# Layers 0 and 3 of a four-layer cross-attention kernel: GpSimd adds two key tiles' probabilities before the denominators' matmuls, and older orders in layers 1 and 3

## The chip, the cores and the metric

The kernel runs on one core of one Trainium2 chip. The metric is device time in microseconds (us), the median of the runs shown; lower is better. Engines are named TensorE (PE in the rows, PEld for its weight loads), VectorE (DVE), ScalarE (ACT), GpSimd (POOL) and SyncE (SP, which issues the DMAs).

## The reference

Four attention layers follow one another, for 4 batches; everything is float32. With width 512 and 512 tokens:

```
x = L0(x, ctx):   LN(x) -> q; ctx -> k, v; 16 heads of 32, softmax over 512 keys; out projection; + residual; LN; MLP 512-2048-512; + residual
x = L1(x, ctx):   q of x; k, v of ctx; 32 query heads of 16 on 8 key heads; scores + mask(512 x 512); softmax; out projection; + residual; LN
x = L2(x, ctx):   q of x; LN(ctx) -> k, v; 16 heads of 32; softmax over 512 keys; x + tanh(gate) * out projection
x = L3(ctx, x):   q of x; keys and values of [ctx, x], 1024 of them, some masked; 16 heads of 32; out projection; + residual; RMS norm; MLP; + residual
```

For each head the softmax is exp(score - row maximum), summed over the keys for the denominator, and multiplied with V for the numerator.

## The kernel before

One loop over the batches (`Fori`, four rounds) holds all four layers; at the end of a round all semaphores are cleared and all engines meet (lines 1144 to 1146). The order of the work is one list, `STEPS`, made by `layer_steps` before anything is issued; each engine walks through it and issues its own part of each step, in that order. So the list is also each engine's queue, and semaphores join the engines.

**Units.** The heads of layers 0, 2 and 3 are worked through in four units of four heads, layer 1's in eight. The keys come in tiles of 128: four in layers 0 to 2, eight in layer 3. A group (u, kt) is one unit and one key tile; layer 0 has 16 groups, layer 3 has 32, layer 1 has 32.

**Scores and probabilities.** For a group TensorE makes two "score" steps of two heads each (L807, transposed: keys in the partitions), in two halves of the score banks, one group ahead of their use. ScalarE takes the exponential into `pt` (L950, 128x1024 each), a ring of four places, two groups deep. The row maximum, with its sign turned, is already in the score product as two extra rows of `qs`, so nothing is subtracted.

**Numerators and denominators.** For each group TensorE multiplies `pt` with V into the bank `num` (L848, four heads side by side, 32 columns of the array each, in eight instructions) and with ones into the bank `den` (L850, the same shape), summed over the unit's key tiles. At the unit's end ("heads") ScalarE copies `num` to `at` (L962), VectorE transposes `den`, inverts it and transposes it back (L1103, L1116, L1120), and GpSimd multiplies both (L658). Layer 1 has V and ones in one product (L827).

**Maxima.** The maxima need the scores in the other orientation: TensorE makes them again (L770 ahead of the layer's groups, L779 between them) and VectorE reduces them (L1061, L1078; in layer 1 with the mask, L1075). Those between the groups are the `fill`; they go through two banks, `ring`. When a unit's maxima are there, "maxT" transposes them (L790), and SyncE copies them into `qs` by DMA (L607). Within a group the fill's steps are dealt out like this (lines 162 to 166):

```
steps += part[0:1] + ahead[0:1] + part[1:2] + ahead[1:2] + part[2:3]
steps += ([("pv_half", n, u, kt)] if n != 1 else []) + [("pv", n, u, kt)]
if kt == L.kt - 1:
    steps.append(("heads", n, u))
steps += part[3:]
```

In layer 3 a written plan deals them: the maxima of unit 2 in groups 3 to 13, those of unit 3 in groups 15 to 22, and the two projections of unit 3's keys in groups 7 and 11. A projection is 3.7 us of TensorE (L682); ScalarE copies it twice (L940, L944), GpSimd takes the difference (L646), and SyncE stacks the parts by DMA (L600).

**Waits around the change.** ScalarE's exponential waits until the place of `pt` four steps back has been read (`PV_OF`). The first numerators of a unit wait until the last unit's `num` and `den` have been read out. The output projection ("o", L862) needs all units' heads, the last one only in its seventh and eighth instruction.

Of the kernel before, what the change touches and what calls it, by code (L numbers as in the profile page):

```python
# [32 lines left out]
P = 128  # L33
B, S, D = 4, 512, 512
NT = S // P
# [7 lines left out]
PTB = 4  # L43
RING = 2
AHEAD = 2

# [52 lines left out]
def layer_steps(L):  # L99
# [29 lines left out]
    elif n == 1:  # L129
        done = 12  # L130
        steps = [("maskT", 0), ("maskT", 1)] + [("xT", 1, "x", c) for c in range(NC)] + [q(0), ("maskT", 2), ("maskT", 3)]
        steps += in_parts([q(1)] + [v(t, 3) for t in range(NT)], early(done), 8)
    elif n == 2:
        done = 16
        steps = [("aT", c) for c in range(NC)] + [("norm", 1, "out"), k(0), v(0), v(1)]
        steps += [("xT", 2, "x", c) for c in range(NC)]
        steps += in_parts([q(0), k(1), v(2), q(1), v(3), k(2), q(2), k(3), q(3)], early(done), 16)
    else:
        done = 32
        steps = [k(0)] + [("xT", 3, "x", c) for c in range(NC)]  # L140
        steps += in_parts([q(0), k(0, 1), q(1), v(4), k(1), v(5), k(1, 1), q(2), v(6), k(2), q(3), v(7), k(2, 1)], early(done), 18)
# [14 lines left out]
    for g, (u, kt) in enumerate(groups):  # L156
# [65 lines left out]
def build(nc, A, out):  # L222
# [10 lines left out]
    with ctx:  # L233
# [93 lines left out]
        maskT_high = sem("maskT_high")  # L327
        exp_done, pv_done = sem("exp_done"), sem("pv_done")
        down_done = sem("down_done")
        mlp_done = sem("mlp_done")  # L330

        N_NORM = order(("norm",))
        N_QK = order(("q", "k"))
        N_PV = order(("pv",))
        N_MLP = {s: NT * i for s, i in order(("mlp_out",)).items()}
# [5 lines left out]

        PV_OF = []
        for _, n, u, s in SCORE_STEPS:
            PV_OF.append(N_PV[("pv", n, u, s // 2)])

# [26 lines left out]
        def last_pv(g):  # L372
            n, u = UNITS[g]
            return N_PV[("pv", n, u, LAYERS[n].kt - 1)]

# [156 lines left out]
        with nc.Fori(0, B) as b:  # L532
            block = nc.Block()
            with block:
# [101 lines left out]
                def _(pool):  # L636
                    for step in STEPS:
# [5 lines left out]
                        elif step[0] in ("q", "k"):  # L643
                            full, high = parts[step[0]]
                            pool.wait_ge(hi_done, N_QK[step])
                            nc.gpsimd.tensor_tensor(full[:, :].bitcast(F32R), full[:, :], high[:, :], ALU.subtract  # L646
                                                    ).then_inc(lo_done, 1)
                        elif step[0] == "heads" and (step[1] != 1 or step[2] % 2):
                            _, n, u = step
# [12 lines left out]
                def _(pe):  # L662
# [23 lines left out]
                    for whole in STEPS:  # L686
# [126 lines left out]
                        elif kind == "pv" and n == 1:  # L813
# [12 lines left out]
                            for j in range(4):  # L826
                                last = nc.tensor.matmul((num, den)[u % 2][32 * j:32 * j + 32, :],  # L827
                                                        vone[:, kt, u // 2, u % 2 * 32:u % 2 * 32 + 32],
                                                        pt[:, (i + j // 2) % PTB, j % 2, :],
                                                        start=kt == 0, stop=kt == L.kt - 1)  # L830
                            last.then_inc(pv_done, 1)
                        elif kind in ("pv_half", "pv"):
# [11 lines left out]
                            for j in range(4):  # L844
                                rows, p_ = slice(32 * j, 32 * j + 32), pt[:, (i + j // 2) % PTB, j % 2, :]
                                if kind == "pv_half":
# [41 lines left out]
                def _(act):  # L888
                    for step in STEPS:
# [55 lines left out]
                        elif kind == "score":  # L945
                            i = SINDEX[step]
                            act.wait_ge(score_full, i + 1)
                            if i >= PTB:
                                act.wait_ge(pv_done, PV_OF[i - PTB])
                            nc.scalar.activation(pt[:, i % PTB], score_banks[:, 2 * (i % 2):2 * (i % 2) + 2, :],  # L950
                                                 ACT.Exp, scale=L.scale).then_inc(exp_done, 1)
                        elif kind == "heads" and n == 1:
                            u = step[2]
                            if u % 2 == 0:
# [3 lines left out]
                                                     ).then_inc(values1_out, 1)  # L958
                        elif kind == "heads":
                            g = unit_at(n, step[2])  # L960
                            act.wait_ge(pv_done, last_pv(g))
                            nc.scalar.activation(at[:, step[2], :], num[:, :], ACT.Copy).then_inc(values_out, 1)  # L962
# [180 lines left out]

            for s in sems:
                nc.sync.sem_clear(s)
            nc.all_engine_barrier()
# [71 lines left out]
```

## Time and profile before

| | |
|---|---|
| median of 3 runs | 4179.82 us (4173.48 to 4180.5) |
| profiled execution | 4177.0 us; its span, first to last instruction, 4175.2 us |
| busy: PE, DVE, ACT, POOL | 3729.6, 1525.7, 1184.9, 293.5 us |
| mean granted TensorE clock | 0.955 of full speed |
| groups of L848 and L850 | 289.2 and 278.6 us of TensorE, x2048 each |

Times in a row of a timeline are counted from the span's start. A row merges instructions of one kind that follow each other ("x8"). A matmul's busy time goes to its modelled end, so that neighbours overlap a little; differences of starts are what a step takes from the engine. The four batches take about 1045 us each and look alike, so one of them is mostly shown.

### The profile page before, as it was taken

To read this page: it belongs to the slowest core of one execution; us is meant where nothing else is said; L and a number is where in the kernel's file an instruction comes from. 1 tells how busy PE (TensorE), PEld (TensorE's weight loads), DVE (VectorE), ACT (ScalarE), POOL (GpSimd) and SP (SyncE) were. 2 spreads that over 40 slices of the span, in tenths; PEclk is the share of its full clock that TensorE was granted. 3 is DMA by queue.
4 is the path that set the end of the run, shared out by engine and by line. 5 is a ranking of instruction groups with operands and counts; after the bars stand their busy time and mean duration, and the time that the engine had idled before them with its cause. 6 is when DMAs were issued, how large, how long until landed. Compare 5 with 4: busy or idle time off the path is not lost. (4 is left out here: it accounts for less than half of the span.)

```text
span 4175.2 us, 39552 instructions
## 1 busy us (share of the span) xinstructions
PE 3729.6 (89%) x14128; PEld 1791.6 (43%) x14128; DVE 1525.7 (37%) x2784; ACT 1184.9 (28%) x1404; POOL 293.5 (7%) x228
## 2 busy tenths in 40 slices
PE   6998899989899889998989988999897998989989
PEld 3444543434344554343434455434343445544434
DVE  3405543530330554353044055435304315443530
ACT  2312333331231232333123123233302312323330
POOL 3000011000100001100010000110001000011000
PEclk9999999999899899998999999999899999999999
DMA  7222154402523115340262311535025231163402
GB/s 141 66 82 40 21 89 65 74 24 93 95 62 91 32 21 91 60 75 25 86 103 62 91 32 21 101 55 84 11 98 90 72 89 23 21 107 52 81 11 101
DMA packets 153873, 275.29 MB, mean 66 GB/s; under 512 B 15584, under 2 KB 22436, under 8 KB 153656
## 3 DMA queue, kind: packets, MB, share of 16 engines
q1 hardware_dynamic: 153668, 272.55, 32.0%
q8 instruction: 130, 2.13, 0.2%
q14 instruction: 75, 0.61, 0.1%
HBM read 157.15 MB, written 4.19 MB: 39 GB/s over the span
## 5 line engine op out<-in xcount | busy, mean ns | idle before, releaser
L950 ACT ACTIVATE pt<-score_banks 128x1024 f32<-128x1024 f32 x768 | 763.8, 1023 | 956.9 <-PE score_banks L811 546.4
L682 PE MATMUL bank<-xT,w 128*128 128x512 f32 x1664 | 753.6, 599 | 36.1 <-ACT xT L923 23.2
L807 PE MATMUL score_banks<-qs,ks 99*128 99x512 f32 (+1 forms) x1280 | 445.8, 426 | 44.5 <-DMA qs<-nm_lo 27.4
L1078 DVE TENSOR_REDUCE mcol<-bank 128x1 f32<-128x512 f32 x512 | 348.3, 689 | 364.0 <-PE bank L779 358.5
L682 PEld LDWEIGHTS bank<-xT,w 128*128 128x128 f32 x1664 | 314.5, 192 | 388.1 <-issue 367.6
L880 PE MATMUL score_banks<-w,wide 128*128 128x512 f32 x1024 | 443.4, 592 | 0.0
L1075 DVE CUSTOM_DVE_ANT_0 bank<-bank,wide 128x512 f32<-128x512 f32 x416 | 286.7, 704 | 306.1 <-PE bank L779 305.6
L1061 DVE TENSOR_REDUCE mcol<-score_banks 128x2 f32<-128x1024 f32 x256 | 311.2, 1223 | 205.6 <-PE score_banks L770 188.0
L779 PE MATMUL bank<-ks,qs 97*128 97x512 f32 (+1 forms) x768 | 329.5, 449 | 61.0 <-DVE mcol L1078 30.5
L807 PEld LDWEIGHTS score_banks<-qs,ks 99*128 99x128 f32 (+1 forms) x1280 | 242.9, 197 | 182.9 <-ACT pt L950 71.3
L1140 DVE TENSOR_TENSOR score_banks<-score_banks,r_down 128x512 f32<-128x512 f32 x32 | 22.4, 700 | 800.4 <-PE score_banks L880 800.4
L880 PEld LDWEIGHTS score_banks<-w,wide 128*128 128x128 f32 x1024 | 194.6, 190 | 244.9 <-issue 244.9
L848 PE MATMUL bank<-pt,v 128*32 128x512 f32 x2048 | 289.2, 638 | 0.0
L770 PE MATMUL score_banks<-ks,qs 97*128 97x512 f32 x512 | 270.4, 610 | 11.9 <-issue 10.8
L850 PE MATMUL bank<-pt,ones 128*32 128x512 f32 x2048 | 278.6, 617 | 0.0
L779 PEld LDWEIGHTS bank<-ks,qs 97*128 97x128 f32 (+1 forms) x768 | 140.9, 193 | 302.1 <-issue 266.8
L968 ACT ACTIVATE wide<-bank,c_up 128x512 f32<-128x512 f32 x128 | 88.0, 687 | 577.6 <-PE bank L682 577.6
L862 PE MATMUL bank<-w,at 128*128 128x512 f32 x512 | 228.3, 599 | 10.9 <-POOL at L658 10.9
L810 PE MATMUL score_banks<-ks,ident_r 128*128 128x512 f32 x512 | 215.2, 420 | 0.0
L811 PE MATMUL score_banks<-ks,ident_r 128*128 128x512 f32 x512 | 214.7, 419 | 0.0
L658 POOL TENSOR_TENSOR at<-at,rden 128x512 f32<-128x512 f32 x64 | 81.4, 1271 | 1744.2 <-DVE rden L1120 1744.2
L737 PE MATMUL bank<-w,ctxT 128*128 128x512 f32 (+1 forms) x384 | 158.9, 545 | 41.9 <-ACT q_full L937 19.9
(112 smaller groups left out, 2924.1 us busy)
## 6 DMA issues: line engine op xcount, KB each, us to landing
ks<-k_high SPq DMA_DIRECT2D x136, 256.0 KB, 5.6
w<-in_up SPq DMA_DIRECT2D x32, 1024.0 KB, 5.1
w<-in_down SPq DMA_DIRECT2D x32, 1024.0 KB, 5.3
qs<-q_high SPq DMA_DIRECT2D x112, 256.0 KB, 6.9
ks<-k_full SPq DMA_DIRECT2D x72, 256.0 KB, 7.1
w<-in_v SPq DMA_DIRECT2D x17, 1024.0 KB, 5.3
w<-in_q SPq DMA_DIRECT2D x16, 1024.0 KB, 5.5
qs<-q_full SPq DMA_DIRECT2D x64, 256.0 KB, 6.5
```

What stands on the lines that cost most here:

```text
L682: last = nc.tensor.matmul(o[:, :], wt[:, c, cols[0]:cols[1]], src[:, c, :], start=(c == 0), stop=(c == NC - 1))
L770: last = nc.tensor.matmul(early_bank(e)[:, a, :], q_of(g)[0:L.row + 1, j, (t + a) * P:(t + a + 1) * P], k_of(g, h, kh)[0:L.row + 1, :], st ...
L779: nc.tensor.matmul(o[:, :], q_of(g)[0:L.row + 1, j, t * P:(t + 1) * P], k_of(g, h, kh)[0:L.row + 1, :], start=True, stop=True).then_inc(ri ...
L807: last = nc.tensor.matmul(o, k_of(g, kt // NT, kh)[0:L.row + 3, kt % NT * P:(kt % NT + 1) * P], q_of(g)[0:L.row + 3, j, :], start=True, st ...
L848: nc.tensor.matmul(num[rows, :], v_at(n, kt)[:, f0:f0 + 32], p_, start=kt == 0, stop=kt == L.kt - 1)
L850: last = nc.tensor.matmul(den[rows, :], ones[:, :], p_, start=kt == 0, stop=kt == L.kt - 1)
L862: last = nc.tensor.matmul(o[:, :], at[:, c, t * P:(t + 1) * P], wt[:, c, :], start=(c == 0), stop=(c == NC - 1))
L880: last = nc.tensor.matmul(score_banks[:, t, :], wide[:, f % 2, m, t * P:(t + 1) * P], wt[:, m, :], start=(f == 0 and m == 0), stop=(f == N ...
L950: nc.scalar.activation(pt[:, i % PTB], score_banks[:, 2 * (i % 2):2 * (i % 2) + 2, :], ACT.Exp, scale=L.scale).then_inc(exp_done, 1)
L1061: nc.vector.tensor_reduce(mcol[:, g % 2, h, 4 * j + t:4 * j + t + 2], early_bank(e), AX.X, ALU.max).then_inc(emax_done, 1)
L1075: nc.vector.tensor_tensor_reduce(bank[:, :], bank[:, :], wide[:, 0, t, :], 1.0, LOWEST, ALU.add, ALU.max, col).then_inc(free_of(step), 1)
L1078: ins = nc.vector.tensor_reduce(col, bank[:, :], AX.X, ALU.max)
```

## The change

In layers 0 and 3 (`PAIRED`) GpSimd adds the probabilities of two neighbouring key tiles into `pair_sum`, in two additions of 128x1024, one for each half of the four heads, and TensorE multiplies only that sum with ones ("den"), once in two groups. The numerators ("num") stay one for each group. The denominators of a pair come behind the numerators of the group after it; a unit's last denominators, and its "heads", come behind the next unit's first numerators. ScalarE's copy of `num` is a step of its own ("num_out"). In these layers `pt` has six places, three groups: the two further ones, and `pair_sum`, lie in `wide`, which the MLP uses later. An exponential waits for the numerators and for the sum that read its place.

In layers 1 and 3 all of a group's fill now stands ahead of its numerators; layer 3's plan ends one group earlier (groups 3 to 12 and 14 to 21). Layer 1 begins with all four mask transposes, then those of x, and its early maxima start in the eleventh part of the projections from q(0) on. The semaphores are cleared by the five engines in turn. The core of the diff:

```diff
     elif n == 1:
-        steps = [("maskT", 0), ("maskT", 1)] + [("xT", 1, "x", c) for c in range(NC)] + [q(0), ("maskT", 2), ("maskT", 3)]
-        steps += in_parts([q(1)] + [v(t, 3) for t in range(NT)], early(done), 8)
+        steps = [("maskT", c) for c in range(NC)] + [("xT", 1, "x", c) for c in range(NC)]
+        steps += in_parts([q(0), q(1)] + [v(t, 3) for t in range(NT)], early(done), 10)
...
-        for part, first, last in ((fill[:two], 3, 13), (fill[two:], 15, 22)):
+        for part, first, last in ((fill[:two], 3, 12), (fill[two:], 14, 21)):
...
-        steps += part[0:1] + ahead[0:1] + part[1:2] + ahead[1:2] + part[2:3]
-        steps += ([("pv_half", n, u, kt)] if n != 1 else []) + [("pv", n, u, kt)]
-        if kt == L.kt - 1:
-            steps.append(("heads", n, u))
-        steps += part[3:]
+        steps += part[0:1] + ahead[0:1] + part[1:2] + ahead[1:2] + (part[2:] if n in (1, 3) else part[2:3])
+        if n in PAIRED:
+            steps.append(("num", n, u, kt))
+            if kt == 0 and u:
+                steps += [("den", n, u - 1, L.kt // 2 - 1), ("heads", n, u - 1)]
+            if kt % 2 == 0 and kt:
+                steps.append(("den", n, u, kt // 2 - 1))
+            if kt == L.kt - 1:
+                steps.append(("num_out", n, u))
+        else:
+            steps += ([("pv_half", n, u, kt)] if n != 1 else []) + [("pv", n, u, kt)]
+            if kt == L.kt - 1:
+                steps.append(("heads", n, u))
+        steps += [] if n in (1, 3) else part[3:]
+    if n in PAIRED:
+        steps += [("den", n, L.units - 1, L.kt // 2 - 1), ("heads", n, L.units - 1)]
...
+        pt_wide = wide[:, 0].rearrange("p (a b) s -> p a b s", a=2)
+        pair_sum = wide[:, 1]
...
+        def wait_pt_free(eng, i):
+            _, n, u, s = SCORE_STEPS[i]
+            back = i - (PTB + 2 if n in PAIRED else PTB)
+            if back >= 0 and SCORE_STEPS[back][1] == n:
+                _, _, u, s = SCORE_STEPS[back]
+                if n in PAIRED:
+                    eng.wait_ge(num_done, N_NUM["num", n, u, s // 2])
+                    eng.wait_ge(pair_summed, 2 * N_DEN["den", n, u, s // 4] - 1 + s % 2)
+                else:
+                    eng.wait_ge(pv_done, N_PV["pv", n, u, s // 2])
...
+                        elif step[0] == "num" and step[3] % 2:                 # GpSimd
+                            d = N_DEN["den", n, u, kt // 2]
+                            first = SINDEX["score", n, u, 2 * (kt - 1)]
+                            if d > 1:
+                                pool.wait_ge(pv_done, N_PV[[s for s in STEPS if s[0] == "den"][d - 2]])
+                            for half in range(2):
+                                wait_probs(pool, first + 2 + half)
+                                nc.gpsimd.tensor_tensor(pair_sum[:, 2 * half:2 * half + 2, :], pt_of(first + half),
+                                                        pt_of(first + 2 + half), ALU.add).then_inc(pair_summed, 1)
...
+                        elif kind == "den":                                    # TensorE
+                            if pair == 0 and g:
+                                pe.wait_ge(sums_out, g)
+                            pe.wait_ge(pair_summed, 2 * N_DEN[step])
+                            for j in range(4):
+                                last = nc.tensor.matmul(den[32 * j:32 * j + 32, :], ones[:, :], pair_sum[:, j, :],
+                                                        start=pair == 0, stop=pair == L.kt // 2 - 1)
+                            last.then_inc(pv_done, 1)
...
-            for s in sems:
-                nc.sync.sem_clear(s)
+            for i, s in enumerate(sems):
+                (nc.sync, nc.vector, nc.scalar, nc.gpsimd, nc.tensor)[i % 5].sem_clear(s)
```

## Rows read from the trace of the kernel before

**Rows 1.** The page's first part: busy us (share of the span) xinstructions.

```profile
PE 3729.6 (89%) x14128; PEld 1791.6 (43%) x14128; DVE 1525.7 (37%) x2784; ACT 1184.9 (28%) x1404; POOL 293.5 (7%) x228
```

**Rows 2.** Windows, layer 0's attention loops of all batches summed: us, each engine's busy.

```profile
sum 232.60, PE 220.73 PEld 87.18 DVE 105.25 ACT 120.64 POOL 15.30; mean PE 55.18 PEld 21.79 DVE 26.31 ACT 30.16 POOL 3.83
```

**Rows 3.** The same of layer 3's attention loops.

```profile
sum 542.51, PE 500.25 PEld 201.06 DVE 200.03 ACT 257.62 POOL 25.59; mean PE 125.06 PEld 50.26 DVE 50.01 ACT 64.41 POOL 6.40
```

**Rows 4.** The same of layer 1's attention loops.

```profile
sum 746.26, PE 665.35 PEld 391.33 DVE 358.55 ACT 271.18 POOL 25.55; mean PE 166.34 PEld 97.83 DVE 89.64 ACT 67.79 POOL 6.39
```

**Rows 5.** TensorE's timeline, layer 0: start, us, line, out<-in, [idle before <-releaser].

```profile
103.51 1.06 PE L848 MATMUL bank<-pt,v 128*32 128x512 f32 x8
104.39 1.04 PE L850 MATMUL bank<-pt,ones 128*32 128x512 f32 x8
105.37 0.50 PE L779 MATMUL bank<-ks,qs 97*128 97x512 f32 x1
...
107.20 1.07 PE L848 MATMUL bank<-pt,v 128*32 128x512 f32 x8
...
112.42 1.04 PE L850 MATMUL bank<-pt,ones 128*32 128x512 f32 x8
```

**Rows 6.** TensorE's timeline, layer 3: a key projection, and a group without maxima.

```profile
805.46 3.70 PE L682 MATMUL bank<-ctxT,w 128*128 128x512 f32 x8
...
892.93 1.21 PE L807 MATMUL score_banks<-qs,ks 99*128 99x512 f32 x4
894.07 1.07 PE L848 MATMUL bank<-pt,v 128*32 128x512 f32 x8
894.95 1.04 PE L850 MATMUL bank<-pt,ones 128*32 128x512 f32 x8
895.92 1.20 PE L807 MATMUL score_banks<-qs,ks 99*128 99x512 f32 x4
```

**Rows 7.** Groups by line, GpSimd: out<-in, count | busy, mean ns | idle before.

```profile
L658 POOL TENSOR_TENSOR at<-at,rden 128x512 f32<-128x512 f32 x64 | 81.4, 1271 | 1744.2 <-DVE rden L1120 1744.2
...
L510 POOL MEMSET vone<- 128x1024 f32 x1 | 1.0, 957 | 0.1
L513 POOL TENSOR_SCALAR_AFFINE_SELECT ident<-ident 128x128 f32<-128x128 f32 x1 | 0.3, 294 | 0.2 <-POOL minus_half L511 0.2
```

**Rows 8.** VectorE's timeline at the end of layer 0's first unit.

```profile
113.53 0.72 DVE L1103 STREAM_TRANSPOSE denT<-bank 128x512 f32<-128x512 f32 x1 [1.19 <-PE bank L850]
```

**Rows 9.** GpSimd's timeline: that unit's product, and a key projection's low part.

```profile
115.43 1.27 POOL L658 TENSOR_TENSOR at<-at,rden 128x512 f32<-128x512 f32 x1 [17.05 <-DVE rden L1120]
...
810.62 1.29 POOL L646 TENSOR_TENSOR k_full<-k_full,k_high 128x512 fp32r<-128x512 f32 x1 [1.87 <-ACT k_high L944]
```

**Rows 10.** ScalarE's timeline behind the same key projection.

```profile
809.20 0.69 ACT L940 ACTIVATE k_full<-bank,c_k 128x512 f32<-128x512 f32 x1 [3.00 <-PE bank L682]
809.92 0.63 ACT L944 ACTIVATE k_high<-k_full 128x512 fp32r<-128x512 f32 x1
```

**Rows 11.** TensorE's timeline: waits in layer 1 and in layer 3.

```profile
427.69 0.47 PE L779 MATMUL bank<-ks 65*128 65x512 f32 x1 [2.16 <-DVE mcol L1075]
...
505.82 0.77 PE L779 MATMUL bank<-ks,qs 65*128 65x512 f32 x1 [2.60 <-DVE mcol L1075]
...
883.90 2.07 PE L807 MATMUL score_banks<-qs,ks 99*128 99x512 f32 x4 [3.13 <-DMA qs<-nm_lo]
885.90 1.94 PE L848 MATMUL bank<-pt,v 128*32 128x512 f32 x8
```

**Rows 12.** Windows behind two of these waits: the column before DMA is PEclk.

```profile
427.70:431.00 3.30, 3.30 (x14) 2.71 (x15) 2.01 (x6) 1.02 (x1) 0.00 (x0) 1.00 0.00 0
...
883.90:887.60 3.70, 3.70 (x12) 1.56 (x16) 0.00 (x0) 1.94 (x2) 0.00 (x0) 0.50 0.01 4
```

**Rows 13.** Instructions of SyncE at a round's end: ns min/median/max, first and last start.

```profile
L1145 SPq EVENT_SEMAPHORE_RANGE_CLEAR  x172: 25/25/49, 1052.7 to 4174.4; - x172
...
L1146 SPq DRAIN  x4: 7/7/7, 1055.5 to 4174.4; - x4
```

More of the change, by code:

```diff
@@ L44 @@
 RING = 2
+PAIRED = (0, 3)
 AHEAD = 2
@@ L333, in build @@
         N_QK = order(("q", "k"))
-        N_PV = order(("pv",))
+        N_PV = order(("pv", "den"))
+        N_NUM = order(("num",))
+        N_DEN = order(("den",))
         N_MLP = {s: NT * i for s, i in order(("mlp_out",)).items()}
@@ L340, in build, with place, pt_of @@
                 N_DOWN[s] = downs
-        PV_OF = []
-        for _, n, u, s in SCORE_STEPS:
-            PV_OF.append(N_PV[("pv", n, u, s // 2)])
+        def place(i):
+            _, n, u, s = SCORE_STEPS[i]
+            return (u * LAYERS[n].slots + s) % (PTB + 2 if n in PAIRED else PTB)
+        def pt_of(i):
+            return pt[:, place(i)] if place(i) < PTB else pt_wide[:, place(i) - PTB]
+        def wait_pt_free(eng, i):
+            _, n, u, s = SCORE_STEPS[i]
+            back = i - (PTB + 2 if n in PAIRED else PTB)
[6 more added lines that the diff above has]
+                    eng.wait_ge(pv_done, N_PV["pv", n, u, s // 2])
+            elif n:
+                eng.wait_ge(pv_done, last_pv(unit_at(n - 1, LAYERS[n - 1].units - 1)))
         def wait_probs(eng, i):
@@ L828, in _ @@
                                                         vone[:, kt, u // 2, u % 2 * 32:u % 2 * 32 + 32],
-                                                        pt[:, (i + j // 2) % PTB, j % 2, :],
+                                                        pt_of(i + j // 2)[:, j % 2, :],
                                                         start=kt == 0, stop=kt == L.kt - 1)
+                            last.then_inc(pv_done, 1)
+                        elif kind == "num":
+                            u, kt = step[2:]
+                            g, i = unit_at(n, u), SINDEX[("score", n, u, 2 * kt)]
+                            if kt == 0:
+                                wait_moved(pe, ("v", n, L.kt - 1))
+                                if g:
+                                    pe.wait_ge(values_out, values_count(g - 1))
+                            wait_probs(pe, i)
+                            wait_probs(pe, i + 1)
+                            for j in range(4):
+                                f0 = u * P + 32 * j
+                                last = nc.tensor.matmul(num[32 * j:32 * j + 32, :], v_at(n, kt)[:, f0:f0 + 32],
+                                                        pt_of(i + j // 2)[:, j % 2, :], start=kt == 0, stop=kt == L.kt - 1)
+                            last.then_inc(num_done, 1)
+                        elif kind == "den":
+                            u, pair = step[2:]
+                            g = unit_at(n, u)
+                            if pair == 0 and g:
+                                pe.wait_ge(sums_out, g)
+                            pe.wait_ge(pair_summed, 2 * N_DEN[step])
+                            for j in range(4):
+                                last = nc.tensor.matmul(den[32 * j:32 * j + 32, :], ones[:, :], pair_sum[:, j, :],
+                                                        start=pair == 0, stop=pair == L.kt // 2 - 1)
                             last.then_inc(pv_done, 1)
@@ L958, in _ @@
                                                      ).then_inc(values1_out, 1)
-                        elif kind == "heads":
+                        elif kind == "num_out" or (kind == "heads" and n not in PAIRED):
                             g = unit_at(n, step[2])
-                            act.wait_ge(pv_done, last_pv(g))
+                            if n in PAIRED:
+                                act.wait_ge(num_done, N_NUM["num", n, step[2], L.kt - 1])
+                            else:
+                                act.wait_ge(pv_done, last_pv(g))
                             nc.scalar.activation(at[:, step[2], :], num[:, :], ACT.Copy).then_inc(values_out, 1)
```

11 lines of the change are left out of this document (6 added, 5 removed).

## The prediction

> **What bounds the kernel now.** I first read the busy shares: TensorE works 89% of the span [rows 1], so work taken off TensorE should count, unless another engine then sets the pace. The change touches the attention loops of layers 0 and 3, so I cut the trace there, from the first numerator to the first output projection, in all four batches. Layer 0 takes 232.60 us in the four (58.15 each), TensorE busy 220.73 of them [rows 2]; layer 3 takes 542.51 (135.63 each), busy 500.25 [rows 3]. GpSimd is nearly empty in both: 15.30 and 25.59 us.
>
> Inside, TensorE's timeline shows the period of one key tile. With three maxima: numerators at 103.51, denominators at 104.39, the next maxima and scores from 105.37, the next numerators at 107.20: 3.69 us, of which the denominators are 0.98 [rows 5]. Without maxima: scores 1.14, numerators 0.88, denominators 0.97, 2.99 in all [rows 6]. Nothing waits in either, so here TensorE is the bound.
>
> **What is removed.** Two key tiles share one set of denominators: of 16 + 32 per batch 24 go, 24 x 0.97 = 23.3 us of TensorE, 93 us in four batches. This would be the gain if the sums that replace them were hidden.
>
> **What is added: GpSimd's sum.** One sum is two additions of 128x1024. The trace has none of that size. GpSimd's 128x512 product takes 1.271 us [rows 7], so 2.54 bounds it from above (twice as many elements, one start); a fill of 128x1024, 0.957 [rows 7], bounds it from below. The small 128x128 select takes 0.294; if its 128 elements cost as in the fill (0.8 ns each, 0.1), the start is some 0.18, and the addition 2 x (1.271 - 0.18) + 0.18 = 2.36. I take that, as the product is the nearest row; a sum is 4.72 us.
>
> There is one buffer for the sum. The next sum waits until the denominators have read it, and the denominators wait for the whole sum, at their place in TensorE's queue, with everything behind them. So sum and denominators alternate and never overlap: denominators 1.04 (until their last result), about 0.07 to the next engine (denominators that start at 112.42 end at 113.46, and VectorE starts at 113.53 [rows 5, 8]), 4.72, and 0.09 for starts: **a chain of 5.92 us for a pair**. TensorE's own work for a pair is 2 x 3.69 - 0.97 = 6.4 with three maxima and 2 x 2.99 - 0.97 = 5.0 with none. So where maxima fill the loop, 0.97 is gained; where none are left, TensorE waits 0.9 and nothing is gained.
>
> **At a unit's end the chain is longer.** The last denominators of a unit come behind the next unit's first numerators; only then can VectorE invert them, and GpSimd multiply the heads. That product stands in GpSimd's queue ahead of the next sum. VectorE starts at 113.53, GpSimd's product at 115.43, 1.90 later [rows 8, 9]. The step is 1.04 + 0.07 + 1.90 + 1.27 + 4.72 + 0.12 = **9.12 us**, three times in each of the two layers.
>
> **Layer 3's late key projections.** Projections of unit 3's keys (groups 7 and 11) are now ahead of that group's numerators, and their low part is taken by GpSimd ahead of the sum. TensorE 3.47 (the 3.70 of [rows 6] less the overlap with the next), ScalarE 0.69 + 0.63 [rows 10], GpSimd 1.29 [rows 9], then the sum: the denominators come 13.9 us after those before, TensorE's own work allowing 9.9. That is a wait of 4 us, twice.
>
> **Layer ends.** The last sum has nothing beside it: TensorE waits 5.92 - 0.97 - 2.0 = 3 us, then the output projection follows as before.
>
> **Sum of the loops.** From the first numerators I take for each denominators' start the later of the chain and TensorE's own work (VectorE's 1.9 us at a unit's end delays maxima too).
> Layer 0: 6.3, 13.0, 22.2, 29.0, 38.1, 44.0, 53.1, 59.0; end 60.0. The first, second and fourth are set by TensorE, the other five by the chain.
> Layer 3: 6.0, 12.4, 19.1, 33.0, 42.1, 56.0, 62.4, 70.1, 79.2, 86.9, 94.7, 100.6, 109.7, 115.6, 121.5, 127.4; end 128.4; nine of the steps are the chain's. The maxima now end a group earlier, which removes two waits a batch for the row of maxima, each about the 3.13 us of the second, at 883.90 [rows 11].
>
> **The clock.** After that wait of 3.13 us the granted clock is 0.50 for 3.7 us, the 1.2 GHz level [rows 12]: numerators take 1.94 [rows 11] instead of 1.06 [rows 5]; four such places, one a batch. After a wait of 2.16 us at 427.69 it stayed at 1.00 [rows 11, 12]. I charge waits of 3 us and more: 0.9 for the slow denominators behind each (the rest hides in the next wait), 1.2 more at a layer's end. Layer 0: two, 2.9. Layer 3: four, with 0.4 for shorter ones, about 4.4, where the before had two. Layer 0 becomes 62.9 (+4.8), layer 3 132.8 (-2.8).
>
> The Trainium skill ("TensorE: Matmul & The Clock Gate", HAM oscillation) says that a kernel whose TensorE waits regularly between short bursts of matmuls is throttled again in every round. The trace agrees behind 883.90 and not behind 427.69; by the rule the loops without maxima would run largely at the lower level, which is rival 2.
>
> **Layer 1's order.** All of a group's maxima now stand ahead of the product with V. TensorE idles 746.26 - 665.35 = 80.9 us in the four loops, 20 a batch [rows 4], largest behind a unit's end, where VectorE inverts while three maxima stand in a row: 2.16 and 2.60 us [rows 11]. Afterwards the maxima are reduced during the product, about 1 us, and the next ones are spaced by scores: some 1.1 us less at three such places, and 2.6 us of low clock behind the second in three of four batches. Three in a row inside a unit wait 0.9 instead of 0.7, nine times. I take -4 a batch; bounds +2 (nothing regained) and -10 (half of the idle time). The mask transposes, moved ahead of layer 1's x transposes, delay the first query projection by 2 us, but the second no longer waits behind them: taken as nothing, either way 1.
>
> **Clearing semaphores.** 172 clears, 43 a batch, stand on SyncE from 1052.7 to its drain at 1055.5, 2.8 us [rows 13]. Nine on each of five engines take 0.6: -2.2 at three boundaries, where all engines wait, and some 0.4 at the end. Total -7; bounds 0 and -9.
>
> **Total.** 4 x (4.8 - 2.8 - 4) = -8, and -7: -15 us. The profiled execution took 4177.0 (span 4175.2 and 1.8 around it), which gives 4162; the median of the runs, 4179.8, is 2.8 above it, so 4165. With additions of 2.54 the fourteen chain-bound steps cost 20 us more; with 0.96 the loops are TensorE-bound nearly everywhere and the time is about 4050.
>
> **Rivals.**
> 1. The clock holds. Waits of up to 4 us leave the matmuls at 2.4 GHz, as behind 427.69. Against it stands 883.90, slow in all four batches. The 7.3 us a batch go: 4136. Chance 0.20.
> 2. The clock falls in the stretches without maxima (eight pairs a batch). A pair at 1.2 GHz is 2 x 4.0 + 1.9 = 9.9 us of TensorE instead of a chain of 5.92; then TensorE no longer waits and the clock returns, so I take every second pair: 8 x 2 = 16 a batch, 10 beyond what is charged, 40 in all: 4205, slower. For it: 0.9 us of waiting in each pair; against it: shorter waits alone mostly left the clock up. It decides from one fall in three pairs on. Chance 0.22.
> 3. Layer 1's order gives nothing: the third maximum waits before the product and holds it up. +2 instead of -4: 4189. Chance 0.13.
> 4. The sums are hidden: an addition far below 2.36. Against it: 1.271 for half the size. 4050 to 4100, chance 0.03.
> The forecast, 4165 (its own range 4152 to 4180), has 0.42.
>
> **Numbers.** A measurement of this kernel can tell about 0.2% from no change, 8.4 us: faster is below 4171, slower above 4188. The forecast's cases fall two thirds faster, one third the same; rivals 1 and 4 are faster; rival 2 is four fifths slower; rival 3 is two thirds the same, one third slower. Faster 0.50, the same 0.27, slower 0.23. The range 4128 to 4202 takes in most of rivals 1, 2 and 3 and the upper bound of the addition.
>
> **What would show it.** GpSimd busy for some 4.7 us in every pair, with gaps only for the denominators; TensorE's longest waits before denominators, released by GpSimd: about 4 us twice in layer 3 behind the key projections and behind the last unit's start, 3 us at both layer ends; steps of about 9 us at unit ends; the maxima's waits in layer 1 below 1.5 us; clears under 1 us. It is wrong if an addition is below 2.0 or above 2.6, if the low clock covers most of the stretches without maxima, or if layer 0's loop is shorter than before.

## The result and the profile after

The changed kernel takes 4121.2 us (median; 4115.8 to 4125.4) against 4176.7 for the kernel before: ratio 0.9875, interval 0.9842 to 0.9907. The prediction said 4165, range 4128 to 4202: right in sign, but 15 us of gain where 55 came, and the time lies below the range. The profiled execution has a span of 4115.6 us, 59.6 less than before.

The page's first part, answering [rows 1]: GpSimd has 450 us more, TensorE 98 less.

```profile
PE 3631.6 (88%) x13360; PEld 1746.8 (42%) x13360; DVE 1533.7 (37%) x2784; ACT 1186.8 (29%) x1404; POOL 743.2 (18%) x420
```

Windows of the changed kernel, each summed over four batches: the loops of layers 0, 3 and 1 (answering [rows 2 to 4]), then the stretch from a round's first transposes to layer 0's first numerators, and the stretch from layer 2's first transposes, behind layer 1's output projection, to the end of layer 2's loop.

```profile
sum 253.67, PE 203.69 PEld 77.98 DVE 105.22 ACT 124.04 POOL 165.24; mean PE 50.92 PEld 19.50 DVE 26.30 ACT 31.01 POOL 41.31
...
sum 549.17, PE 467.05 PEld 185.46 DVE 209.60 ACT 260.23 POOL 325.54; mean PE 116.76 PEld 46.37 DVE 52.40 ACT 65.06 POOL 81.39
...
sum 696.54, PE 639.89 PEld 381.03 DVE 352.66 ACT 269.97 POOL 25.46; mean PE 159.97 PEld 95.26 DVE 88.17 ACT 67.49 POOL 6.37
...
sum 282.52, PE 239.22 PEld 122.22 DVE 127.14 ACT 76.46 POOL 44.58; mean PE 59.80 PEld 30.56 DVE 31.78 ACT 19.11 POOL 11.14
...
sum 488.87, PE 442.89 PEld 202.92 DVE 238.37 ACT 202.61 POOL 59.89; mean PE 110.72 PEld 50.73 DVE 59.59 ACT 50.65 POOL 14.97
```

The last two stretches of the kernel before (and one round of the first, whose third column from the right is the granted clock):

```profile
1059.60:1136.02 76.42, 65.62 (x173) 32.98 (x174) 32.08 (x44) 19.71 (x29) 11.14 (x9) 0.88 0.66 102
...
sum 299.11, PE 252.91 PEld 127.92 DVE 128.32 ACT 79.29 POOL 44.61; mean PE 63.23 PEld 31.98 DVE 32.08 ACT 19.82 POOL 11.15
...
sum 503.55, PE 456.36 PEld 207.19 DVE 235.29 ACT 202.97 POOL 59.91; mean PE 114.09 PEld 51.80 DVE 58.82 ACT 50.74 POOL 14.98
```

So the loops of the two layers with the sums became longer, layer 0's by 21.1 us and layer 3's by 6.7; layer 1's became 49.7 shorter, and the two stretches outside the loops 16.6 and 14.7. TensorE's waits are what is left of a stretch beside its busy time: in the four loops of layer 0 it now waits 50.0 us (253.67 - 203.69; before 11.9), in those of layer 3 82.1 (before 42.3), in those of layer 1 56.6 (before 80.9).

TensorE's timeline after: the sums' waits in layers 0 and 3, and two waits for the row of maxima in layer 3. A row's last bracket is TensorE's wait ahead of it and who ended it.

```profile
153.74 1.93 PE L898 MATMUL bank<-wide,ones 128*32 128x512 f32 x8 [3.59 <-POOL wide L691]
...
160.47 1.93 PE L898 MATMUL bank<-wide,ones 128*32 128x512 f32 x8 [3.52 <-POOL wide L691]
...
800.04 1.07 PE L898 MATMUL bank<-wide,ones 128*32 128x512 f32 x8 [3.60 <-POOL wide L691]
...
822.07 0.38 PE L835 MATMUL bank<-ident,mcol 128*16 128x128 f32 x1 [2.31 <-DVE mcol L1153]
...
862.11 0.28 PE L835 MATMUL bank<-ident,mcol 128*16 128x128 f32 x1 [2.40 <-DVE mcol L1153]
```

Groups of instructions after, with their count, busy us and mean ns: one of the three forms of GpSimd's additions (the price taken was 2.36 us), the denominators with their waits, and VectorE's join of a unit's maxima. Below them the same join in the kernel before.

```profile
L691 POOL TENSOR_TENSOR wide<-pt 128x1024 f32<-128x1024 f32 x72 | 168.9, 2367 | 38.6 <-PE bank L898 26.4 <-ACT pt L1018 12.2
...
L898 PE MATMUL bank<-wide,ones 128*32 128x512 f32 x768 | 118.6, 694 | 87.2 <-POOL wide L691 87.1
...
L1153 DVE TENSOR_TENSOR mcol<-mcol 128x16 f32<-128x16 f32 x8 | 11.7, 1468 | 0.8
```

```profile
L1082 DVE TENSOR_TENSOR mcol<-mcol 128x16 f32<-128x16 f32 x8 | 1.4, 175 | 0.8
```

### The profile page after: what moved, and what is told of

The parts are those of the page before. It is cut to its first block and busy times, and to the rows that moved or that the text cites. A ratio compares the mean times of both kernels' runs of the same rounds, so it can differ in the third digit from the quotient of the medians.

```text
span 4115.6 us, 38108 instructions
## 1 busy us (share of the span) xinstructions
PE 3631.6 (88%) x13360; PEld 1746.8 (42%) x13360; DVE 1533.7 (37%) x2784; ACT 1186.8 (29%) x1404; POOL 743.2 (18%) x420
## 5 line engine op out<-in xcount | busy, mean ns | idle before, releaser
L1018 ACT ACTIVATE pt<-score_banks 128x1024 f32<-128x1024 f32 x648 | 648.8, 1023 | 804.5 <-PE score_banks L856 478.1
L852 PE MATMUL score_banks<-qs,ks 99*128 99x512 f32 (+1 forms) x1280 | 448.6, 428 | 18.0 <-ACT pt L1018 16.6
L824 PE MATMUL bank<-ks,qs 97*128 97x512 f32 (+1 forms) x768 | 326.7, 442 | 55.1 <-DVE mcol L1149 25.0
L931 PE MATMUL bank<-w,at 128*128 128x512 f32 x512 | 241.9, 630 | 6.8 <-POOL at L703 6.8
L681 POOL TENSOR_TENSOR q_full<-q_full,q_high 128x512 fp32r<-128x512 f32 x64 | 81.2, 1268 | 820.0 <-ACT q_high L1013 820.0
L1174 DVE STREAM_TRANSPOSE denT<-bank 128x512 f32<-128x512 f32 x80 | 57.3, 716 | 450.8 <-PE bank L898 289.5
L855 PE MATMUL score_banks<-ks,ident_r 128*128 128x512 f32 x512 | 206.5, 403 | 0.0
L856 PE MATMUL score_banks<-ks,ident_r 128*128 128x512 f32 x512 | 206.2, 403 | 0.0
L898 PE MATMUL bank<-wide,ones 128*32 128x512 f32 x768 | 118.6, 694 | 87.2 <-POOL wide L691 87.1
```

The costliest lines, as they stand in the source:

```text
L824: nc.tensor.matmul(o[:, :], q_of(g)[0:L.row + 1, j, t * P:(t + 1) * P], k_of(g, h, kh)[0:L.row + 1, :], start=True, stop=True).then_inc(ri ...
L852: last = nc.tensor.matmul(o, k_of(g, kt // NT, kh)[0:L.row + 3, kt % NT * P:(kt % NT + 1) * P], q_of(g)[0:L.row + 3, j, :], start=True, st ...
L855: nc.tensor.matmul(o, ident_r[:, :], maskT[:, 0, kt, :], start=False, stop=False)
L856: last = nc.tensor.matmul(o, ident_r[:, :], maskT[:, 1, kt, :], start=False, stop=True)
L931: last = nc.tensor.matmul(o[:, :], at[:, c, t * P:(t + 1) * P], wt[:, c, :], start=(c == 0), stop=(c == NC - 1))
L1018: nc.scalar.activation(pt_of(i), score_banks[:, 2 * (i % 2):2 * (i % 2) + 2, :], ACT.Exp, scale=L.scale).then_inc(exp_done, 1)
```

## Experiments: which part did it

Below, low-clock time is the time that TensorE spent at the lower level: the length of a stretch times 2 x (1 - granted clock), as the lower level is half of the upper. The clocks have two digits, so over four batches it is known to some 5 us. A matmul at the lower level takes up to twice as long (1.94 us for 1.06 [rows 5, 11]), so half of the low-clock time is what the clock costs at most. Ratios are to the kernel before, which was run beside each experiment (medians of 4167.7 to 4169.6 us). The letters name the theories in the expectations.

**The change without its sums.** `PAIRED = (0, 3)` becomes `PAIRED = ()`, which also takes `pt` back to four places; the orders and the clears of the change stay.

> The changed kernel without its sums: layers 0 and 3 compute the denominators of every key tile again; layer 1's order, layer 3's order and the spread clears stay. Theory A (the sums lengthen both loops, the gain is all elsewhere): layer 0's loops come back from 253.7 to about 230 us in four batches, layer 3's from 549 to about 535, GpSimd's busy time from 743 to about 290, total about 4085 (4070 to 4100), so faster than the changed kernel by some 36. Rival B (the 24 denominators taken off a batch are where the gain comes from, since they are 93 us of TensorE): about 4170, back at the kernel before.

It takes 4062.9 us, ratio 0.9745 (0.9719 to 0.9770). The sums do not carry the gain, they cost 1.3% (0.9875 - 0.9745 = 0.0130), 54 us. Windows of this kernel, loops of layers 0 and 3:

```profile
sum 230.45, PE 218.61 PEld 86.93 DVE 105.27 ACT 120.53 POOL 15.31; mean PE 54.65 PEld 21.73 DVE 26.32 ACT 30.13 POOL 3.83
...
sum 508.59, PE 479.64 PEld 195.70 DVE 199.55 ACT 254.89 POOL 25.59; mean PE 119.91 PEld 48.93 DVE 49.89 ACT 63.72 POOL 6.40
```

Layer 0's loop returns to the length before; layer 3's is 40.6 us shorter than with sums and 33.9 shorter than before. The expectation had 535 there: layer 3's order was worth more than believed. Over all stretches of the two profiles the account is: the sums take 93 us of work off TensorE, and add 88 us of waits (370 to 458) and 98 us of low-clock time (230 to 328), worth up to 49.

**Layer 1's order alone**, on the kernel before:

```diff
-... + ahead[1:2] + part[2:3]
+... + ahead[1:2] + (part[2:] if n == 1 else part[2:3])
-        steps += part[3:]
+        steps += [] if n == 1 else part[3:]
```

> The kernel before with one edit: in layer 1 all of a group's maxima stand ahead of the product with V. Theory A (this order gives most of the gain): layer 1's loops from 746 to about 697 us, TensorE's idle time in them from 81 to about 57, and the granted clock there from 0.945 to about 0.97; total about 4127 (4110 to 4140). Rival C (the order gives the 16 us of the prediction; the rest of the change's gain is the clock, set by something else of the change): about 4160.

It takes 4122.3 us, ratio 0.9885 (0.9858 to 0.9911), as theory A had it. Windows, layer 1's loops and the stretch up to the end of layer 2's loop:

```profile
sum 705.01, PE 649.90 PEld 387.08 DVE 352.87 ACT 270.29 POOL 25.53; mean PE 162.47 PEld 96.77 DVE 88.22 ACT 67.57 POOL 6.38
...
sum 489.14, PE 442.87 PEld 203.11 DVE 238.43 ACT 202.91 POOL 59.88; mean PE 110.72 PEld 50.78 DVE 59.61 ACT 50.73 POOL 14.97
```

TensorE's timeline shows one kind of wait that went, ahead of a transposed row of maxima: the kernel before, then this one.

```profile
438.70 0.27 PE L790 MATMUL bank<-ident,mcol 128*16 128x128 f32 x1 [0.90 <-issue]
```

```profile
442.54 0.27 PE L790 MATMUL bank<-ident,mcol 128*16 128x128 f32 x1 [0.32 <-DVE mcol L1075]
```

The loops lose 41.3 us. Of these 25.8 are waits (80.9 to 55.1). The other 15.5 are shorter busy time; the low-clock time falls from 82 to 64 us, which explains up to 9 of them, and the rest is not explained. The stretch behind, in which nothing was edited, loses another 14.4, with its granted clock at 1.00 in all four batches (before: 31 us of low-clock time there). These are single profiles, and the one of the kernel before is among its slower ones; but in all profiles kept, a batch's loop takes 182.1 to 188.9 us with layer 1's old order and 173.0 to 177.1 with the new.

**Layer 3's order alone** (the same edit with `n == 3`, and the plan's bounds 3 to 12 and 14 to 21):

> The kernel before with layer 3's order and plan alone (all of a group's fill ahead of the product, maxima ended a group earlier), no sums. Theory A (the order gains what the kernel without sums showed, the sums give it back): layer 3's loops from 542 to about 509 us, idle 42 to 29, low-clock time 60 to 8, total about 4135. Rival G (the prediction's size: two waits of 3.13 us and one slow key tile a batch): about 4145. Rival J (the gain needs the other orders): above 4155.

It takes 4141.0 us, ratio 0.9922 (0.9888 to 0.9955), between A and G; the loops bear out A:

```profile
sum 510.38, PE 481.47 PEld 195.81 DVE 199.53 ACT 254.79 POOL 25.56; mean PE 120.37 PEld 48.95 DVE 49.88 ACT 63.70 POOL 6.39
```

That is 32.1 us less: waits fall from 42.3 to 28.9, and the other 18.7 are shorter busy time, which the clock can account for (low-clock time 60 before, 10 here). The order and the plan's bounds were not tried apart.

**Layer 1's start alone** (`("maskT", c) for c in range(NC)` first, `q(0)` in parts):

> The kernel before with one edit: layer 1 starts with all four mask transposes, and its first two query projections go in parts between the maxima. Theory A: the 57.0 us from the mask transposes to layer 1's first product shorten by 2 a batch, total about 4168. Rival D (nothing; what the stretch gained came from the clock): 4176 within 8.

It takes 4162.6 us, ratio 0.9982 (0.9965 to 0.9998): a small gain; the stretch from the mask transposes to the first product is 218.6 us in four batches instead of 228.1, as theory A had it.

**The clears, spread and doubled.** First the change's loop alone, then instead `for s in sems + sems: nc.sync.sem_clear(s)`.

> The kernel before with one edit: the semaphores are cleared by five engines in turn. Theory A (only the time in which all engines wait): TensorE's idle time at a round's start from 9.2 to about 8.0 us, three times, total about 4172. Rival E (a shorter wait at the round's start also keeps TensorE's clock up behind it, in the stretch up to layer 0's first numerators, 75 us in rounds 2 to 4 before and 69.7 after): about 4157.

With the spread clears the kernel takes 4152.9 us, ratio 0.9965 (0.9947 to 0.9983). Timeline of the second round's start, in the kernel before and in this one, then windows of this one's rounds 2 to 4 up to layer 0's first numerators:

```profile
1059.60 3.77 PE L717 MATMUL bank<-ident,v 128*128 128x128 f32 x16 [9.32 <-issue]
```

```profile
1059.38 3.77 PE L717 MATMUL bank<-ident,v 128*128 128x128 f32 x16 [7.88 <-issue]
```

```profile
1059.38:1131.84 72.46, 62.08 (x174) 31.75 (x174) 31.71 (x44) 19.01 (x29) 11.16 (x9) 0.92 0.69 107
2093.53:2163.67 70.14, 59.82 (x174) 30.51 (x174) 31.69 (x44) 19.04 (x28) 11.16 (x9) 0.96 0.70 111
3121.14:3191.45 70.31, 60.03 (x174) 30.60 (x174) 31.72 (x44) 19.69 (x29) 11.17 (x9) 0.96 0.70 111
```

The waits at the three starts fall from 9.2 to 7.7 us, 4.3 in all; the stretches behind them from 75.2 to 71.0, 12.7 in all, at a higher clock (0.92 to 0.96; before 0.88 to 0.93). That is rival E, for a wait made shorter.

> The kernel before, every semaphore cleared twice by SyncE. Theory E (a longer wait at a round's start also costs clock behind it, as the spread clears gained 15 us for some 4 of waiting): TensorE's wait at a round's start from 9.2 to about 12 us, total about 4190. Rival M (only the wait counts, and what else the spread clears gained is where the low clock happened to fall): 4 x 2.8 us, about 4179.

With the doubled clears it takes 4178.9 us, ratio 1.0017 (0.9998 to 1.0037): the wait rises to 11.7 us and costs only itself, as M says; the stretches behind are 75.1 us, as long as before. So a longer wait costs no more clock here: behind 9.2 us it had already fallen. In the eight kernels with the spread clears these 24 stretches are 69.5 to 72.8 us long; with the old clears none is under 73.6.

**The sums alone**, with all the old orders and clears:

> The kernel before with the pairing alone: GpSimd's sums in layers 0 and 3 and the late last denominators, all orders and the clears as before. Theory A (the sums cost what the kernel without them showed, 58 us, whatever the orders): about 4227, slower than the kernel before. Rival L (the old order of layer 3 already waits at the same places, so part of the sums' cost is hidden there): 4195 to 4205. Rival B (the denominators taken off are a gain, as 24 x 0.97 x 4 = 93 us of TensorE would have it): below 4168.

It takes 4200.0 us, ratio 1.0070 (1.0049 to 1.0091), in the range of rival L. The loops of layer 3:

```profile
sum 556.55, PE 465.12 PEld 187.65 DVE 204.88 ACT 261.98 POOL 325.71; mean PE 116.28 PEld 46.91 DVE 51.22 ACT 65.50 POOL 81.43
```

That is 14.0 more than before, where with the new order the sums add 40.6. L's reason, that the loop already waited at the same places, explains little of it: the waits rise by 49.2 us here (42.3 to 91.4) and by 53.2 with the new order (28.9 to 82.1). The difference is mostly clock: with the old order it was low already, and low-clock time rises from 60 to 103 us; with the new order it rises from 8 to 91.

The parts add up: -1.15% (layer 1's order), -0.78 (layer 3's), -0.35 (clears) and -0.18 (layer 1's start) make -2.46%; together, without the sums, they measured -2.55%; the sums put back 1.3%.

## Experiments: why the sums cost

**One buffer, or GpSimd's duration?** `split`: VectorE takes the second addition of each pair. `inplace`: GpSimd adds onto the second tile's probabilities, eight places instead of six, denominators one key tile later. `inplace_split`: both.

```diff
-    nc.gpsimd.tensor_tensor(pair_sum[:, 2 * half:2 * half + 2, :], pt_of(first + half), pt_of(first + 2 + half), ALU.add)
+    engine.tensor_tensor(pt_of(first + 2 + half), pt_of(first + half), pt_of(first + 2 + half), ALU.add)
```

> The changed kernel, with VectorE taking the second of a pair's two additions beside GpSimd's first; the sum's one buffer and the orders stay. Theory A (the loops lose what the chain of sum and denominators takes: 1.04 + 0.07 + 4.7 + 0.1 against 5.0 us of TensorE's own work): the chain becomes 1.04 + 0.07 + 2.4 + 0.1 = 3.6, so TensorE waits for it at the layers' ends alone, layer 0's loops go from 253.7 to about 205, layer 3's from 549 to about 452, total about 3980 (3965 to 4000). Rival B (TensorE's clock: fewer matmuls between the same short waits keep it low): layer 3's low-clock time stays near 90 us, total above 4040. Rival F (the two engines slow each other, or VectorE, which works its queue in order, brings the maxima late): additions well above 2.37 us or new waits for maxima, total 4020 to 4080.

`split` takes 4075.9 us, ratio 0.9758 (0.9724 to 0.9793): 1.2% less than the changed kernel, where theory A had 3.4%. It is in the range of rival F, and VectorE's and GpSimd's timelines of this kernel show how:

```profile
112.01 1.21 DVE L392 TENSOR_TENSOR wide<-wide,pt 128x1024 f32<-128x1024 f32 x1
...
120.53 2.40 DVE L392 TENSOR_TENSOR wide<-pt,wide 128x1024 f32<-128x1024 f32 x1
```

```profile
119.49 2.36 POOL L392 TENSOR_TENSOR wide<-pt,wide 128x1024 f32<-128x1024 f32 x1
```

GpSimd's addition ends at 121.85; VectorE's, begun at 120.53, ends 1.08 later, where alone it takes 1.21. So VectorE's addition stands still until GpSimd's ends: they take turns. The clock has a part as well: low-clock time in layer 3's loops is 57 us, not near the 90 of rival B, but in layer 0's it is 50, more than the changed kernel's 38.

> The changed kernel, with GpSimd doing both additions but writing the sum over the second tile's probabilities, so that two pairs are in work: eight places instead of six and no buffer for the sum, denominators one key tile later. Theory A: the alternation of sum and denominators is gone, GpSimd's 4.72 fits into TensorE's 5.0 to 6.4 of a pair, except at a unit's end (1.27 more) and at a layer's end, where 4.7 + 1.0 + 1.9 + 1.3 us have nothing beside them: layer 0's loops about 230, layer 3's about 480, total about 4025 (4005 to 4050). Rival H (the duration of the additions is what counts, not the buffer): about 4120, as the changed kernel.

`inplace` takes 4059.7 us, ratio 0.9725 (0.9690 to 0.9760): without the alternation of sum and denominators the kernel is 1.5% faster. It misses A's 4025; waits for maxima stay, 0.9 to 1.5 us each, and the wait at a layer's end is longer than the changed kernel's 3.5, in this kernel's timeline at layer 0's end:

```profile
158.35 1.94 PE L902 MATMUL bank<-wide,ones 128*32 128x512 f32 x8 [4.76 <-POOL wide L391]
```

> Both: the sum in place of the second tile, half of it by each of VectorE and GpSimd. Theory A: no wait of the sum is left but the layers' ends (2.4 + 1.0 + 1.9 + 1.3 us), total about 3990, a little above the split alone (3980), since its sums wait for the second numerators. Rival F: 4020 to 4080.

`inplace_split` takes 4037.2 us, ratio 0.9666 (0.9635 to 0.9697), in rival F's range. GpSimd's additions take 3.24 and 3.42 us here (means of their two groups), as VectorE's starts first and GpSimd's stands still for most of its 1.23 us, in the two timelines:

```profile
103.92 1.23 DVE L391 TENSOR_TENSOR pt<-pt 128x1024 f32<-128x1024 f32 x1 [0.33 <-ACT wide L1022]
```

```profile
103.96 3.42 POOL L391 TENSOR_TENSOR pt<-pt 128x1024 f32<-128x1024 f32 x1 [5.43 <-ACT wide L1022]
```

**No sum at a layer's end.** In place, GpSimd alone, and the last unit's last pair takes its denominators from both tiles directly:

```diff
-                steps.append(("sum", n, u, kt // 2))
+                if (u, kt) != (L.units - 1, L.kt - 1):
+                    steps.append(("sum", n, u, kt // 2))
...
-        steps += [("den", n, L.units - 1, L.kt // 2 - 1), ("heads", n, L.units - 1)]
+        steps += [("den_all", n, L.units - 1, L.kt // 2 - 1), ("heads", n, L.units - 1)]
```

> The kernel with GpSimd's sums in place, and in each of the two layers the last pair of the last unit without a sum: its denominators are taken from the probabilities of both tiles, as before. Theory A (a sum at a layer's end has nothing beside it): the waits of 4.76 and 4.03 us before the last denominators go, 0.97 comes back, and the low clock behind them goes: 3.5 to 4.5 us at each of eight ends, total about 4028 (4015 to 4040). Rival N (VectorE's inversion and GpSimd's product bound the end anyway): above 4048.

It takes 4011.0 us, ratio 0.9606 (0.9576 to 0.9635): the best version, better than the forecast, 2.7% below the changed kernel. Its loops of layers 0 and 3:

```profile
sum 214.11, PE 194.57 PEld 79.51 DVE 105.22 ACT 122.39 POOL 146.74; mean PE 48.64 PEld 19.88 DVE 26.31 ACT 30.60 POOL 36.68
...
sum 482.38, PE 446.11 PEld 184.87 DVE 200.96 ACT 259.48 POOL 307.44; mean PE 111.53 PEld 46.22 DVE 50.24 ACT 64.87 POOL 76.86
```

Layer 0's loops are 16.3 us under those without sums, layer 3's 26.2: here, at last, part of the denominators' 93 us is gained.

> The same with half of each sum on VectorE. Theory A: the two waits of 2.67 us before the last denominators go, total about 4018 (4005 to 4028). Rival N: above 4030.

It takes 4026.9 us, ratio 0.9647 (0.9617 to 0.9677): above A's forecast, within its range, and slower than GpSimd alone (4022.9 to 4029.2 against 4009.2 to 4013.9). With the end's wait gone VectorE's help is a loss. In the profiles it lies in layer 0's loops (222.5 us for 214.1), not in layer 3's (479.3 for 482.4); why, no run shows.

## Experiments: the clock behind layer 1

Why does the clock hold behind layer 1 when layer 1's order changes? Theory Q says that the order itself does it, theory P that only the places of the waits in time count. Three or seven redundant matmuls ahead of layer 1's second output tile move all that follows by 2.6 or 6.0 us a batch, as the output projection takes 17.9 or 21.3 us instead of 15.3; that is twice what the expectations took. No wait is touched.

```diff
+    for r in range(3 if (n, t, c) == (1, 1, 0) else 0):
+        nc.tensor.matmul(o[:, :], at[:, c, t * P:(t + 1) * P], wt[:, c, :], start=True, stop=True)
```

> The kernel before with layer 1's new order, and three redundant matmuls of 128x512 ahead of its second output tile (their result is overwritten): everything behind starts about 1.4 us later. Theory Q (the order itself keeps the clock up): the stretch from layer 1's output projection to the end of layer 2's loop keeps its 550 us plus 4 x 1.4, low-clock time near 0. Theory P (where the waits lie in time decides): low-clock time of 10 us or more there in the four batches.

> The same with seven redundant matmuls, about 3.1 us. Q: 550 plus 4 x 3.1, low-clock time near 0. P: 10 us or more in this one, if not in the one with three.

These two take 4131.8 and 4136.9 us (0.9909 and 0.9921): the granted clock stays at 1.00 there in all eight batches, as Q has it.

> The kernel before, its old order, with the three redundant matmuls. Q: low-clock time there stays between 20 and 40 us as in the kernels with the old order. P: it vanishes in this one or in the one with seven, or falls in all four batches.

> The kernel before, its old order, with seven. Q: 20 to 40 us of low-clock time. P: as for three.

These two take 4177.4 and 4187.3 us (1.0023 and 1.0045). With three, one batch of four stays at 1.00 up to layer 2's loop (before: one, another). With seven all four do, 66.0 to 66.2 us each instead of 66.3 to 70.2, and then all four of layer 2's loops take 57.9 us at 0.97 instead of 56.3 to 57.7. Windows of the one with seven, over both:

```profile
sum 496.02, PE 449.85 PEld 203.41 DVE 238.45 ACT 202.79 POOL 59.92; mean PE 112.46 PEld 50.85 DVE 59.61 ACT 50.70 POOL 14.98
```

Neither theory alone holds. With the old order a shift by busy work moves the falls from one stretch to the next (P); with the new order neither shift brings them (Q), though single batches of the kernels with sums in place have them (59.6 us for 56.4 in one of layer 2's loops without a sum at the end). Why the old order makes them frequent is not settled.

## Why the prediction was wrong, step by step

- **The addition and the chain: right.** 2.37 us against 2.36. Layer 0's loop became 63.4 us a batch, forecast 62.9; the two waits of 3 us and more came where they were forecast, at the last unit's start and at the layer's end (3.59, 3.52), with the denominators behind them at 1.93. Rival 4 is out. Rival 1 is out too, as the clock fell there; behind the 3.60 us at 800.04 the denominators still ran in 1.07, but the next numerators, five us later, in 1.94.
- **Layer 3: wrong in sign.** A batch's loop takes 137.3 us, forecast 132.8, before 135.6. Two terms that were netted each came out larger. The order alone gains 8.0 a batch: 3.3 of waits, with the two before the scores gone [rows 11], and 4.7 of busy time with the clock held; the sums put back 10.1. The waits at the last unit's start and at the layer's end came (3.58, 3.59), and one of the two behind key projections (3.60). At the other place, and at 862.11, TensorE waits for VectorE instead: the join of maxima takes 1468 ns and not 175, a mechanism the forecast lacked (below). Rival 2's fall of the clock is there in part: low-clock time in these loops is 91 of 549 us, without sums 8, so it costs up to 10 us a batch where 4.4 was charged (the charge's own terms, four at 0.9, 1.2 and 0.4, make 5.2). The prediction drew from the rule of the Trainium skill ("TensorE: Matmul & The Clock Gate", HAM oscillation) that the loops without maxima run "largely at the lower level". Behind the last maxima (windows below: first batch, then all four, after and without the sums) the granted clock is 0.84, a third of the time at the lower level, and without the sums 1.00. The sums' whole cost in layer 3, 40.7 us, lies there, where no maxima stand between the denominators:

```profile
862.38:902.92 40.54, 32.27 (x173) 9.84 (x172) 2.24 (x5) 18.75 (x20) 24.68 (x11) 0.84 0.00 1
...
sum 162.03, PE 128.89 PEld 39.36 DVE 8.97 ACT 75.01 POOL 98.69; mean PE 32.22 PEld 9.84 DVE 2.24 ACT 18.75 POOL 24.67
```

```profile
863.35:893.67 30.32, 30.32 (x213) 10.61 (x213) 2.24 (x5) 18.05 (x19) 1.28 (x1) 1.00 0.01 2
...
sum 121.31, PE 121.31 PEld 42.48 DVE 8.96 ACT 72.21 POOL 5.11; mean PE 30.33 PEld 10.62 DVE 2.24 ACT 18.05 POOL 1.28
```

- **Layer 1's order: the step that failed.** "I take -4 a batch; bounds +2 and -10": alone it brought 48 us (1.15%), 12 a batch. The waits went as described (2.16, 2.60 and 1.21 gone), and with them five waits of 0.90 a batch ahead of the transposed maxima that were in no term: 6.4 us of waiting a batch instead of 3.3. The nine longer waits that were to cost 1.8 did not come: what is left there is 0.7. Of the clock at most 2 us were charged (2.6 us of low clock in three of four batches; the terms as listed, -3.3, -2 and +1.8, make -3.5 rather than -4); up to 2.3 came in the loop, and 3.6 in the stretch behind it, which the forecast held constant. Another 1.6 of shorter busy time in the loop stays open. Rival 3 is out.
- **Clears: mis-sized.** The forecast was -7 us (bounds 0 and -9); the run says -15 (-7 to -22). The waits gave 4.3 for 6.6; the clock behind a round's start was not thought of.
- **Layer 1's start: mis-sized.** It was taken as nothing, either way 1 us a batch; about 2 a batch came.

The clock is behind much of this. The forecast priced it only right behind single long waits, from 3 us on, because after the 2.16 us at 427.69 it stayed at 1.00 [rows 12]. That was one batch of four. The same wait stands in the other three (1469.12, 2510.31, 3544.33), and in each the clock falls some 1.7 us behind it. The third batch of the kernel before, timeline and windows:

```profile
2510.31 0.47 PE L779 MATMUL bank<-ks 65*128 65x512 f32 x1 [2.16 <-DVE mcol L1075]
```

```profile
2510.32:2511.70 1.38, 1.38 (x6) 1.16 (x7) 1.26 (x4) 0.00 (x0) 0.00 (x0) 1.00 0.00 0
2511.80:2515.30 3.50, 3.50 (x10) 2.57 (x8) 0.76 (x2) 1.02 (x1) 0.00 (x0) 0.51 0.00 0
```

So waits under 3 us were not free of it, and a look at all four batches would have shown that. That the total moved the right way is in part luck: the loops of layers 0 and 3, taken as +8 us together, became 28 us longer, and the orders and clears, taken as -23, brought about 70 when they were run alone.

## What to carry to other kernels

Price the clock on both sides, and read it in every round of a loop: here an order that removed waits of 0.9 to 2.6 us gained about as much again in granted clock, in its own stretch and in the next (layer 1: 26 us of waits, some 23 of clock). Work moved to an idle engine was only hidden once the next sum could run beside the denominators of the last, and once the sums with nothing beside them, at a layer's end, were left out: the sums cost 1.3% with one buffer and gained 1.4% in place without the last one. Test the parts of a bundled change one by one; here four gains of 2.5% together hid a loss of 1.3%.

## What the runs showed of the hardware

**VectorE and GpSimd take turns.** In layer 3 of the changed kernel, VectorE's 128x16 join beside GpSimd's additions, in two timelines:

```profile
820.59 1.42 DVE L1153 TENSOR_TENSOR mcol<-mcol 128x16 f32<-128x16 f32 x1
```

```profile
819.65 4.65 POOL L691 TENSOR_TENSOR wide<-pt,wide 128x1024 f32<-128x1024 f32 x2
```

It ends at 822.01, when the first addition (2.36) is over; in the kernel before it took 175 ns in all eight places, and without the sums, in the same order, 176. The wait stands inside VectorE's own busy time, and it lengthens TensorE's waits there to 2.31 and 2.40 us (without the sums 1.06 and 1.06). VectorE's reductions, with one input, from a bank, keep their 689 ns. The Trainium skill ("SBUF — State Buffer", SBUF: two separate sides) says that a VectorE operation with two inputs in SBUF and a GpSimd operation that reads SBUF hold a shared port pair in turn, the second blocked until the first ends. The rows here agree, and so do those of `split` (2.40 us for 1.21, VectorE second) and `inplace_split` (3.42 for 2.37, GpSimd second).

**One program's time follows its clock.** 23 executions of the kernel before, on one chip, lie between 4151.6 us (mean granted clock 0.963) and 4183.6 (0.953): the same instructions, at another mean clock. The four batches of one execution differ as well: the wait of 2.16 us above is followed by a fall in three of them and not in the first.
